# VectorE's order in a fused attention and LoRA kernel: both halves of the LoRA features ahead of the last pair's maximum

## What was changed

In VectorE's list of the loop (six turns, g = 1 to 6), `hidden(b, 0)` goes ahead of the sum of pair 2, and `s_shifted(g, 3)` and `s_maximum(g, 3)` come later: the bias of pair 3 behind `hidden(b, 1)`, its maximum behind `h_rest(b, 1)`. The operations are the same, and the other engines' lists are too.

```diff
                 coef_3(b)
+                hidden(b, 0)
                 s_total(g, 2)
-                hidden(b, 0)
-                s_shifted(g, 3, False)
                 h_rest(b, 0)
                 hidden(b, 1)
+                s_shifted(g, 3, False)
+                h_rest(b, 1)
                 s_maximum(g, 3)
                 s_transpose(g, 1, False)
-                h_rest(b, 1)
                 s_total(g, 3)
```

## The computation

```python
# x: (64, 32, 512); attention with 32 query heads, one key/value head of 16
x = x + attn(cond(x, cond_128, ...), Wq, Wkv, Wo)
# attn: softmax(scores + alibi bias, causal) @ v, then @ Wo
# second half: y = grouped 9-tap convolution of x + a context per batch, then
base   = einsum('bsi,oi->bso', y, W_org)
scores = einsum('bk,ek->be', y.mean(axis=1) @ Wq.T, lora_keys) / sqrt(128)
coeffs = softmax(scores)                       # 8 experts
h      = einsum('bsi,eir->bser', y, lora_down) # rank 64
delta  = einsum('be,bser,ero->bso', coeffs, h, lora_up)
x = x + base + delta
```

## Baseline

| what | us |
|---|---|
| median of 3 runs (lowest, highest) | 403.09 (402.52, 403.76) |
| the profiled execution, its own time | 403.36 |
| span of the profiled execution | 401.6 |
| TensorE busy in matmuls | 369.7 (92%) |
| VectorE busy | 287.6 (72%) |
| GpSimd busy | 170.2 (42%) |
| ScalarE busy | 151.6 (38%) |

### One profiled run, no edit

The page is one execution under the profiler, slowest core; times in us unless marked ns, Lnnn a source line. Parts: engine busy times, 40 slices in busy tenths (PEclk is TensorE's granted clock), DMA queues, the critical chain, the costliest instruction groups (busy, mean ns, idle before and its releaser), DMA issues.

```text
span 401.6 us, 6453 instructions
## 1 busy us (share of the span) xinstructions
PE 369.7 (92%) x2224; PEld 327.0 (81%) x2224; DVE 287.6 (72%) x499; ACT 151.6 (38%) x276; POOL 170.2 (42%) x144
## 2 busy tenths in 40 slices
PE   4896769999999999999999999999999999969896
PEld 3696569897999789888989789888989799867695
DVE  2779665799559975698569965897569954995443
ACT  4463552244342552245243353245134433242300
POOL 7448994078015921196016901394107601530000
PEclk9896989999999999999999999999999999999999
DMA  8706103200440034101430033102420044001301
GB/s 278 270 12 225 53 1 119 65 2 27 130 135 0 0 104 123 60 0 58 129 100 0 28 104 105 52 0 87 129 71 0 26 123 140 1 2 50 106 2 52
DMA packets 22638, 29.82 MB, mean 74 GB/s; under 512 B 2400, under 2 KB 12768, under 8 KB 22624
## 3 DMA queue, kind: packets, MB, share of 16 engines
q1 hardware_dynamic: 22064, 28.31, 22.8%
q10 hardware_dynamic: 560, 1.32, 0.9%
HBM read 19.13 MB, written 8.39 MB: 69 GB/s over the span
## 4 chain that ended last, share of the span: by engine, by line
PE 56%; DVE 28%; issue 5%; ACT 4%; DMA 3%; POOL 2%; DVEq 0%; SPq 0%
PE rows L343 7%; PE rows L345 7%; PE rows L344 7%; PE feat L343 6%; PE feat L345 6%; PE feat L344 6%; DVE soft L1052 4%; PE aux L343 4%; DVE ssum L1062 3%; PE aux L345 3%; PE aux L344 3%; DVE smx L1057 3%; PE feat L395 2%; DVE o_h L1042 2%; PE score L343 2%
## 5 line engine op out<-in xcount | busy, mean ns | idle before, releaser
L850 POOL TENSOR_TENSOR soft<-soft,smx 128x512 f32<-128x512 f32 x32 | 34.1, 1067 | 85.4 <-DVE smx L1057 84.5
L837 POOL TENSOR_TENSOR vdiag<-tmp,keep 128x1024 fp32r<-128x1024 f32 x8 | 15.7, 1968 | 83.8 <-DVE tmp L1026 83.8
L635 ACT ACTIVATE soft<-soft 128x512 f32<-128x512 f32 x32 | 20.1, 629 | 49.0 <-POOL soft L850 49.0
L861 POOL TENSOR_TENSOR soft<-soft,srec 128x512 f32<-128x512 f32 x32 | 36.3, 1135 | 1.8 <-DVE srec L1064 1.8
L343 PE MATMUL feat<-c_y,wd 128*128 128x256 f32 x128 | 36.9, 288 | 0.0
L344 PE MATMUL feat<-c_y,wq 128*128 128x256 f32 x128 | 36.2, 283 | 0.0
L344 PE MATMUL feat<-c_y,wd 128*128 128x256 f32 x128 | 36.2, 283 | 0.0
L343 PE MATMUL feat<-c_y,wq 128*128 128x256 f32 x128 | 36.2, 283 | 0.0
L345 PE MATMUL feat<-c_y,wq 128*128 128x256 f32 x128 | 36.2, 283 | 0.0
L345 PE MATMUL feat<-c_y,wd 128*128 128x256 f32 x128 | 36.2, 283 | 0.0
L599 ACT ACTIVATE probsT<-soft 128x512 fp32r<-128x512 f32 x32 | 20.1, 628 | 29.7 <-DVE soft L1075 29.7
(11 more groups left out here) (192 smaller groups left out, 1141.7 us busy)
## 6 DMA issues: line engine op xcount, KB each, us to landing
xin<-swap SPq DMA_DIRECT2D x16, 256.0 KB, 2.8
xin<-in_x SPq DMA_DIRECT2D x7, 512.0 KB, 3.3
x<-in_x SPq DMA_DIRECT2D x14, 256.0 KB, 2.6
swap<-x SPq DMA_DIRECT2D x14, 256.0 KB, 2.4
out<-x SPq DMA_DIRECT2D x14, 256.0 KB, 2.1
kdiag<-soft SPq DMA_DIRECT2D x64, 32.0 KB, 2.0
wq_raw<-in_wq SPq DMA_DIRECT2D x2, 512.0 KB, 8.3
wo_raw<-in_wo SPq DMA_DIRECT2D x2, 512.0 KB, 9.8
```

The source lines that it names most:

```text
L635: act.activation(soft[:, p % 3, :], soft[:, p % 3, :], ACT.Exp).then_inc(s_exp, 1)
L837: pool.tensor_tensor(vdiag[:, :, :, 0].rearrange("p s b c d -> p (s b) c d"), vnat.rearrange("p (n e) -> p n e", e=2 * HD)[:, :, HD:2 * HD ...
L850: pool.tensor_tensor(s, s, smx[:, p, :].unsqueeze(2).to_broadcast((P, 2 * HC, SEQ)), ALU.subtract).then_inc(s_sub, 1)
L861: pool.tensor_tensor(s, s, srec[:, p, :].unsqueeze(2).to_broadcast((P, 2 * HC, SEQ)), ALU.mult).then_inc(s_norm, 1)
```

## Forecast, written ahead of the run

TensorE was taken to bound the kernel, with VectorE's list deciding at each turn's end when it may go on. Six turns at 1.2 us: 403.1 + 7.2 = 410.3; forecast 410.0 us, range 407.0 to 411.8.

## Timing with the edit

Change in run time: +0.73%.

The changed kernel takes 406.42 us (median of 11 runs, 404.71 to 408.19) against 403.39 us for the kernel before (11 runs, 402.12 to 404.46). The ratio is 1.0073, with a 95% interval of 1.0049 to 1.0096: it is slower by 3.0 us, or by 2.0 to 3.9 us with the interval.

A forecast was written before the change was run, and what follows sets the result against it.

The forecast's parts named there:

- The main cause: End of each turn: pair 3's maximum, now behind the second rest, delays the attention on it about 1.2 us; slower, chance 0.88.
- The gain of `lora_up`: After the first rest in each turn: lora_up starts up to 0.92 us earlier, but the win is spent waiting at pair 3's attention.
- The later maximum: Pair 3's maximum on VectorE, behind the second rest: starts near 225.4 instead of 224.18, 1.2 us later.
- a chain of the same length as before: From pair 3's maximum to its rest: length unchanged, so the rest and its attention come about 1.2 us later.
- the cheaper case: Second rest on VectorE: if it runs in 0.7 us because GpSimd disturbs it less, the cost is 0.8 us a turn.
- a full cancelling: Pair 3's chain behind the maximum shortens by as much as it starts later: about 400.5 us; chance of faster 0.07.

## Afterwards

### Why the prediction was right in its direction and wrong in its size

The forecast was 410.0 us, with a range of 407.0 to 411.8; 406.42 us was measured. Its reasoning and what became of it:

**The main cause, confirmed.** The kernel became slower because the maximum of the last softmax pair starts 1.09 us later in each turn, of which 0.62 us reach TensorE. The prediction said that the maximum of the last softmax pair becomes later because it now stands behind the rest of the second half of the LoRA features, that the chain from it to the second attention product has no slack, and that this outweighs the earlier start of `lora_up`. In the fourth turn the maximum starts at 225.27 instead of 224.18 us and the attention product at 233.03 instead of 232.41. With the maximum, and the transpose behind it, put back ahead of that rest, the kernel took 402.4 us, ratio 0.9984 with an interval of 0.9958 to 1.001, and the turn shrank from 44.84 to 44.30 us, against 44.21 before. With nothing moved but that rest ahead of the maximum, it took 408.23 us, and 403.17 us was measured for the kernel before beside both.

**The gain of `lora_up`, seen and spent.** The prediction said that `lora_up` could start up to 0.92 us earlier and that the win is spent waiting at the second attention product. It starts 1.08 us earlier (222.72 instead of 223.80), and 0.87 and 0.60 us of waits for the probabilities stand in place of its 0.92. The larger one is at the first attention product, which the prediction did not name: GpSimd's rest of pair 1 comes behind the late subtraction and ends at 229.31 instead of 228.70. In the kernel with the maximum put back, `lora_up` also starts early, idles 1.12 us for the second half instead, and gains nothing.

**The later maximum, nearly the size.** The prediction put the start of the maximum at 225.4 us, 1.2 us later than before; it starts at 225.27, 1.09 us later. Most of the difference is the rest of the second half, which takes 1.03 us and not 1.13: it waits for another operation of GpSimd, which ends at 224.80.

**The step that failed: "a chain of the same length as before".** The way from the start of the maximum to the start of the last rest took 7.40 us before and takes 6.92 us after. The prediction let the whole 1.2 us through, 7.2 us in six turns; the turn is 1.09 - 0.48 = 0.61 us longer by the chain, 0.63 us by the turns' length, and six turns make 3.8 us (measured between medians: 3.0; between runs with one granted clock, 0.983: 3.8). The old order had held GpSimd up in this chain: the second rest ran against GpSimd's subtraction and stretched the normalization behind it from 1.05 to 1.50 us. Moving the rest ahead of the maximum took that collision away. An unused subtraction with two SBUF inputs, put into VectorE's idle time behind the maximum, brought the 1.50 us back and cost 0.46 us a turn (410.2 us); a reduction with one SBUF input, 0.64 us long, in the same place cost nothing (406.61 us, the same turn of 44.84 us). So 0.45 of the 0.48 us are the collision, and they are most of the error of 0.57 us a turn (1.2 - 0.63).

The prediction did name this shortening, but only as a possibility: it gave the cheaper case as the second rest itself becoming shorter (0.8 us a turn), and a full cancelling as the way to a faster kernel. The trace of the kernel before could have sized it. A GpSimd normalization of 1.50 us beside others of 1.05 us, starting while VectorE subtracts two SBUF tiles, says 0.45 us, and 1.2 - 0.45 = 0.75 us a turn gives 403.1 + 4.5 = 407.6 us. That would still be 1.2 us above the measured median. Of that, 6 x 0.12 = 0.7 us is the rest of the error in a turn; the remaining 0.5 us lies within the interval of the measurement, and the comparison at one granted clock leaves nothing of it.

The section "SBUF: two separate sides" of the page "SBUF — State Buffer" of the Trainium skill says that VectorE and GpSimd share one pair of ports under an exclusive lock held for a whole instruction, and that VectorE needs it when it has two SBUF inputs and the GpSimd operation reads SBUF. The traces agree: with two SBUF inputs VectorE's operation ended 0.54 to 0.55 us after GpSimd's, with one it took 0.64 us beside it.

### What to carry to other kernels

When an operation is moved past the head of a chain, price two things: by how much the head starts later, and which collisions between VectorE and GpSimd the move makes or removes inside the chain. An operation whose duration differs from its sisters of the same form (1.50 beside 1.05 us, 1.32 beside 0.69 us) carries such a wait in its own duration, and the order of the lists can remove it. An engine's early start earned nothing here, as its second input, or the next thing it needed, came no earlier; look for that input before counting such a gain.

### What the hardware showed

In this kernel VectorE and GpSimd took turns even where both had work ready: when VectorE's two-input operation stood waiting for GpSimd's subtraction, it ran before GpSimd's next operation, which followed without idle time in its list (with the extra subtraction put in: GpSimd's subtraction ended at 227.82, VectorE's at 228.37, and the normalization that had started at 227.78 ended at 229.28, 0.91 us after VectorE's). In the kernel before, the normalization behind such a collision took 1.50 us in all six turns, and 1.05 us in all six of the changed kernel. A waiting VectorE operation ended 0.54 to 0.55 us after GpSimd's, less than the 0.69 us that it takes alone, which would fit if a part of it is done ahead of the wait; no run here shows that. Both waits appear as busy time: VectorE was busy 7.1 us longer in the faster kernel.
